# The front of a layer kernel redone: x loaded whole and normed in place, weights split on one engine, and the loop's prologue beside the inverse norms

### What is the reference?

```python
xn = layernorm(x)
# attention: a gated linear recurrence over the tokens of a sequence, 16 heads of 8
q, k, v = silu(xn @ Wq.T), silu(xn @ Wk.T), silu(xn @ Wv.T)
f = log_sigmoid(xn @ Wf.T)
k = k / max(norm(k, per head), 1e-12)
S = exp(f) * S + k[:, None] * v[None, :];  o = q @ S      # token by token
o = layernorm(o * sigmoid(xn @ Wg1.T @ Wg2.T)) * ln_w
attn = o @ Wo.T
# experts: the best 2 of 8, hidden width 512
w = softmax(top2(xn @ Wg + bg))
ffn = sum over the 2 experts e of w_e * (((xn @ W0[e] + b0) * silu(xn @ W1[e] + b1)) @ W2[e] + b2)
out = x + attn + ffn
```

### What does the change do?

All 16 units of x are loaded at once, straight into `xn_all`, and normed there in place, all four tiles by VectorE. The standard deviations are taken in groups of four units by one ScalarE and one VectorE instruction. GpSimd splits the weights alone (the high part by a copy, the low part by a subtraction), two experts ahead of its constants and six behind. The loops of the front are unrolled. The copy of x into the output stands ahead of the stores of normed rows. `front_over` no longer waits for the inverse norms: their reciprocal, transposes, copies and stores come in two parts, the columns of the first two units (128 of 1024) and the rest, and stand among the prologue's projections; the first gathers now wait for `front_over`. The buffers `inv_t` and `ss_t` are no longer aliases of x's old buffer. In the diff "..." marks what is left out.

```diff
-NORM_DVE = 3
+GROUP = 4
...
-        inv_t = x_rows[:, 0:2].rearrange("p m j d -> p (m j d)")
-        ss_t = x_rows[:, 2:4].rearrange("p m j d -> p m (j d)")
...
+            def load_x(u):
+                sp.dma_start(xn_all[:, UT * u:UT * u + UT, 0:D], x_units[u]).then_inc(x_in[u], 16)
+
+            load_x(0)
+            load_x(1)
             for dst, src in FIRST_LOADS:
                 sp.dma_start(dst[:], src).then_inc(proj_in, 16)
-            for u in range(1, 4):
-                load_x(u, u)
+            for u in range(2, UNITS):
+                load_x(u)
...
             load_raw(0)
             load_raw(1)
-            pass_units(1)
-            for dst, src in EARLY_LOADS[6:]:
+            for dst, src in EARLY_LOADS:
                 sp.dma_start(dst[:], src).then_inc(consts_in, 16)
-            for e in range(2):
-                store_split(e)
-                load_raw(e + 2)
-            pass_units(2)
-            for e in range(2, E):
+            for e in range(E):
                 store_split(e)
                 if e + 2 < E:
                     load_raw(e + 2)
+            for i in range(E):
+                n = T // E
+                sp.dma_start(out[n * i:n * i + n], x[n * i:n * i + n]).then_inc(out_began, 16)
...
             load_down(0, 0, load_up(0, 0))
-            sp.wait_ge(inv_ready, 1)
             for i in range(2):
                 sp.wait_ge(k_out[i], 16 * (UNITS // 2))
             sp.wait_ge(table_done, 1)
-            sp.wait_ge(inv_out, 16 * E)
+            sp.wait_ge(ss_done, UNITS)
             sp.sem_inc(front_over, 1)
+
+            inv_tiles = inv_dram.rearrange("h (g t p) -> t h g p", t=E, p=P)
+            sp.wait_ge(inv_t_ready, 1)
+            for t in range(E):
+                sp.dma_start(inv_tiles[t][:, 0], inv_t[H * t:H * t + H, 0:P]).then_inc(inv_first_out, 16)
+            sp.wait_ge(inv_first_out, 16 * E)
             load_keys(0, 0)
             sp.wait_ge(v_out, 16)
             for v in range(HD):
                 load_values(0, v)
+            sp.wait_ge(inv_t_ready, 3)
+            for t in range(E):
+                sp.dma_start(inv_tiles[t][:, 1:E], inv_t[H * t:H * t + H, P:E * P].rearrange("h (g p) -> h g p", p=P)
+                             ).then_inc(inv_out, 16)
+            sp.wait_ge(inv_out, 16 * E)
...
-            def low_weights(e, par):
-                pool.wait_ge(w_hi_ready, e + 1)
-                stand_apart(pool)
-                lo = w_cur[:, par, 2 * HID:4 * HID]
-                hi = w_cur[:, par, 0:2 * HID].bitcast(F32)
-                pool.tensor_tensor(lo, w_raw[:, par].rearrange("p i n -> p (i n)"), hi, ALU.subtract
-                                   ).then_inc(w_split, 1)
-
-            def step_1(u, m, k):
-                n, m1, k1 = back(u, m, k, 1)
-                if exists(n):
-                    pool.wait_ge(rstd_ready, n + 1)
-                    stand_apart(pool)
-                    for j in range(NORM_DVE, UT):
-                        ins = norm_tile(pool, n, m1, j)
-                    ins.then_inc(xn_pool, 1)
-                if m % 2 == 0 and not (isinstance(u, int) and u < 4):
-                    low_weights(2 * (k - 1) + m // 2, m // 2)
-
-            for u in range(UNITS + 4):
-                step_1(u, u % 4, u // 4)
-
 
             pool.memset(ones_b[:], 1.0).then_inc(pool_consts, 1)
             pool.memset(ones_e[:], 1.0).then_inc(pool_consts, 1)
             pool.memset(not_first[:, :, 1:TILES], 1.0).then_inc(pool_consts, 1)
             pool.memset(not_first[:, :, 0:1], 0.0).then_inc(pool_consts, 1)
             pool.memset(zero_b[:], 0.0).then_inc(pool_consts, 1)
+
+            def split_weights(e, par):
+                pool.wait_ge(raw_in[par], 32 * (e // 2 + 1))
+                wait(pool, w_out[par], 16 * (e // 2))
+                lo, hi = w_cur[:, par, 2 * HID:4 * HID], w_cur[:, par, 0:2 * HID]
+                raw = w_raw[:, par].rearrange("p i n -> p (i n)")
+                pool.tensor_copy(hi, raw).then_inc(w_hi_ready, 1)
+                pool.wait_ge(w_hi_ready, e + 1)
+                pool.tensor_tensor(lo, raw, hi.bitcast(F32), ALU.subtract).then_inc(w_split, 1)
+
+            split_weights(0, 0)
+            split_weights(1, 1)
...
+            for e in range(2, E):
+                split_weights(e, e % 2)
...
+            pool.wait_ge(pads_out, 32)
+            pool.wait_ge(front_over, 1)
...
-            def std_of(u, m):
-                act.wait_ge(stats_ready, u + 1)
-                wait(act, rstd_ready, u - 3)
-                act.activation(std[:, m], mean_var[:, m, :, 1], ACT.Sqrt, bias=eps_col[:, 0:1]
+            def std_of(b):
+                act.wait_ge(stats_ready, GROUP * (b + 1))
+                tiles = slice(GROUP * UT * b, GROUP * UT * (b + 1))
+                act.activation(std[:, tiles], mean_var[:, tiles, 1], ACT.Sqrt, bias=eps_col[:, 0:1]
                                ).then_inc(std_ready, 1)
 
-            def high_part(u, par):
+            def high_part(u):
...
-            def high_weights(e, par, n):
-                act.wait_ge(raw_in[par], 32 * (n + 1))
-                wait(act, w_out[par], 16 * n)
-                act.activation(w_cur[:, par, 0:2 * HID], w_raw[:, par].rearrange("p i n -> p (i n)"), ACT.Copy
-                               ).then_inc(w_hi_ready, 1)
-
-            def step_1(u, m, k):
-                if exists(u):
-                    std_of(u, m)
-                if exists(u - 1):
-                    high_part(u - 1, (m - 1) % 2)
-                if exists(u - 2):
-                    logits_row(u - 2, m % 2)
-                if m % 2 == 0 and not (isinstance(u, int) and u < 4):
-                    high_weights(2 * (k - 1) + m // 2, m // 2, k - 1)
-
-            pipeline(act, step_1)
+            for s in range(GROUP, UNITS + GROUP + 5):
+                if s % GROUP == 0 and s <= UNITS:
+                    std_of(s // GROUP - 1)
+                if 0 <= s - GROUP - 3 < UNITS:
+                    high_part(s - GROUP - 3)
+                if 0 <= s - GROUP - 4 < UNITS:
+                    logits_row(s - GROUP - 4)
...
+            act.wait_ge(routed, 1)
+            act.copy(tokens_in[:].rearrange("p q s -> p (q s)"), token_of[:, 0:2 * SUBS]).then_inc(tokens_in_ready, 2)
+            act.activation(probe[:, 1:2], eps_col[:, 0:1], ACT.Sqrt)
             act.wait_ge(ss_ready, 4)
             act.activation(k_len[:], ss[:], ACT.Sqrt).then_inc(len_ready, 1)
...
+            def inverse_columns(i, first, end, turns):
+                act.wait_ge(inv_turned, turns)
+                act.activation(inv_t[:, 512 * i + first:512 * i + end], bank[5 + i][:, first:end], ACT.Copy
+                               ).then_inc(inv_t_ready, 1)
...
             values(0, 0)
+            inverse_columns(0, 0, P, 1)
             decays(0, 0)
             queries(0, 0)
             gates(0, 0)
+            inverse_columns(0, P, 512, 2)
+            inverse_columns(1, 0, 512, 3)
             slot_high_part(0, 0)
...
-            def statistics(u, m, k):
-                dve.wait_ge(x_in[m], 16 * (k + 1))
-                wait(dve, xn_ready, u - 3)
-                wait(dve, xn_pool, u - 3)
+            def statistics(u):
+                dve.wait_ge(x_in[u], 16)
+                wait(dve, stats_ready, u - 1)
                 for j in range(UT):
-                    ins = dve.bn_stats(bn[:, m, j], x_rows[:, m, j])
+                    ins = dve.bn_stats(bn[:, u % 2, j], xn_all[:, UT * u + j, 0:D])
                 ins.then_inc(bn_ready, 1)
 
-            def means(u, m):
+            def means(u):
                 dve.wait_ge(bn_ready, u + 1)
-                stand_apart(dve)
                 for j in range(UT):
-                    ins = dve.bn_aggr(mean_var[:, m, j], bn[:, m, j])
+                    ins = dve.bn_aggr(mean_var[:, UT * u + j], bn[:, u % 2, j])
                 ins.then_inc(stats_ready, 1)
 
-            def inverse_std(u, m):
-                dve.wait_ge(std_ready, u + 1)
-                dve.reciprocal(rstd[:, m], std[:, m]).then_inc(rstd_ready, 1)
-
-            def norm_rows(u, m, k):
-                dve.wait_ge(rstd_ready, u + 1)
-                stand_apart(dve)
-                for j in range(NORM_DVE):
-                    ins = norm_tile(dve, u, m, j)
+            def inverse_std(b):
+                tiles = slice(GROUP * UT * b, GROUP * UT * (b + 1))
+                dve.wait_ge(std_ready, b + 1)
+                dve.reciprocal(rstd[:, tiles], std[:, tiles]).then_inc(rstd_ready, 1)
+
+            def norm_rows(u):
+                dve.wait_ge(rstd_ready, u // GROUP + 1)
+                for j in range(UT):
+                    t = UT * u + j
+                    ins = dve.tensor_scalar(xn_all[:, t, 0:D], xn_all[:, t, 0:D], mean_var[:, t, 0:1],
+                                            rstd[:, t:t + 1], sub, mul)
                 ins.then_inc(xn_ready, 1)
 
-            def low_part(u, par):
```

(148 more changed lines are left out.)

21 lines of the change are left out of this document (1 added, 20 removed).

### What did one profiled run look like?

How to read it: one execution, slowest core, us unless ns; L and a number is a source line. 1 busy time by engine, 2 the same in 40 slices (tenths; PEclk the granted TensorE clock), 3 DMA queues, 4 the chain that set the end, 5 groups by cost and what they waited for, 6 DMA issues and landing times. The chain is left out here.

```text
span 829.7 us, 13090 instructions
## 1 busy us (share of the span) xinstructions
PE 615.3 (74%) x3363; PEld 457.1 (55%) x3364; DVE 596.6 (72%) x1089; ACT 360.2 (43%) x812; POOL 498.0 (60%) x352
## 2 busy tenths in 40 slices
PE   4345666553799879989888778797988878878950
PEld 3223422222577757767566656576866656656840
DVE  7555489681889978898798885878888879773310
ACT  3232447661325444643445434355354543542520
POOL 2323500003268777677777868778777786787884
PEclk9995669895799979999999998889999999999895
DMA  4267529615798877797787886859788687665543
GB/s 125 91 227 253 186 95 289 218 38 153 228 263 214 210 217 183 189 283 168 190 220 180 240 209 142 234 123 274 162 212 232 158 240 192 136 155 130 128 85 31
DMA packets 102780, 151.54 MB, mean 183 GB/s; under 512 B 16610, under 2 KB 62804, under 8 KB 96852
## 3 DMA queue, kind: packets, MB, share of 16 engines
q1 hardware_dynamic: 64084, 118.45, 45.9%
q0 software_dynamic: 34048, 24.24, 20.2%
q10 hardware_dynamic: 4608, 8.39, 2.7%
HBM read 115.10 MB, written 40.13 MB: 187 GB/s over the span
## 5 line engine op out<-in xcount | busy, mean ns | idle before, releaser
L615 POOL DMA_INDIRECT out_rows<-y_rows,tokens_out x144 | 262.2, 1821 | 59.4 <-issue 40.2
L603 POOL DMA_INDIRECT slot_rows<-xn_dram,tokens_in x152 | 178.8, 1176 | 156.2 <-issue 135.8
L772 ACT ACTIVATE gated<-psum,bias_cur 128x512 f32<-128x512 f32 x144 | 99.2, 689 | 224.4 <-PE psum L1221 223.8
L1372 PE MATMUL psum<-w_cur,hidden 128*128 128x128 f32 x1152 | 157.4, 292 | 0.0
L1116 DVE TENSOR_TENSOR_SCAN state<-decay,kv 128x512 f32<-128x512 f32 x128 | 156.1, 1219 | 0.1
L1087 DVE SCALAR_TENSOR_TENSOR hidden<-psum,bias_cur,gated 128x512 f32<-128x512 f32 x144 | 106.3, 738 | 63.2 <-ACT gated L772 56.2
L1372 PEld LDWEIGHTS psum<-w_cur,hidden 128*128 128x128 f32 x1152 | 148.7, 202 | 0.1
L1219 PE MATMUL psum<-xs_hi,w_cur 128*128 128x512 f32 x288 | 125.4, 436 | 5.6 <-issue 3.5
L1220 PE MATMUL psum<-xs_lo,w_cur 128*128 128x512 f32 x288 | 116.2, 403 | 0.0
L1221 PE MATMUL psum<-xs_hi,w_cur 128*128 128x512 f32 x288 | 116.0, 403 | 0.0
L1107 DVE TENSOR_TENSOR kv<-v_wide,k_cur 128x512 f32<-128x512 f32 x128 | 87.6, 684 | 4.9 <-DVE k_cur L1099 2.4
(11 more groups left out here) (149 smaller groups left out, 883.0 us busy)
## 6 DMA issues: line engine op xcount, KB each, us to landing
w_cur<-w_dram SPq DMA_DIRECT2D x37, 1024.0 KB
v_wide<-v_dram SPq DMA_DIRECT2D x128, 256.0 KB, 5.4
w_cur<-in_w SPq DMA_DIRECT2D x37, 256.0 KB
w_dram<-w_cur SPq DMA_DIRECT2D x8, 1024.0 KB, 4.9
xn_dram<-xn_all SPq DMA_DIRECT2D x16, 272.0 KB, 5.0
x_rows<-in_x SPq DMA_DIRECT2D x16, 256.0 KB, 3.1
w_raw<-in_w SPq DMA_DIRECT2D x16, 256.0 KB, 5.3
k_dram<-k_cur ACTq DMA_DIRECT2D x16, 256.0 KB, 2.3
```

What stands on the lines that cost most here:

```text
L603: pool.indirect_dma_start(slot_rows[:, q, s], None, xn_dram, bass.IndirectOffsetOnAxis(tokens_in[:, q, s:s + 1], 0)).then_inc(rows_in[q], 16)
L615: pool.indirect_dma_start(out, bass.IndirectOffsetOnAxis(tokens_out[:, q, s:s + 1], 0), y_rows[:, q, s], None, compute_op=ALU.add).then_in ...
L772: act.activation(gated[:, c % 2], g_ps[c][:, :], ACT.Silu, bias=bias_cur[:, q, HC + c:HC + c + 1]).then_inc(gated_ready, 1)
L1372: ins = pe.matmul(rows_ps, hidden[:, q, c, P * s:P * s + P], w2_cur[:, q, c], start=False, stop=(c == HC - 1))
```

### How long did it take before?

| what | value |
|---|---|
| time, median of 3 | 828.52 us (827.83 to 829.54) |
| the profiled execution's own time | 831.39 us |
| its span | 829.7 us |
| mean granted clock of TensorE | 0.895 |
| busy: PE, VectorE, ScalarE, GpSimd | 615.3, 596.6, 360.2, 498.0 us |
| VectorE in the first 230 us: group `mean_var<-bn` x64 | 6.1 us busy |
| VectorE in the first 230 us: group `logits<-psum,bias_g` x16 | 3.2 us busy |
| VectorE, three norm tiles at 33.78 us, GpSimd idle | 0.86 us |
| VectorE starts its first `kv` product of the loop | 211.84 us |
| 20 to 40 us: GB/s moved, DMA share | 87, 0.29 |
| 40 to 60 us: GB/s moved, DMA share | 247, 0.74 |
| 140 to 160 us: GB/s moved, DMA share | 305, 0.94 |

### What happened to the run time?

Faster: a run takes 5.1% less time than it did.

| | before | after |
|---|---|---|
| time, median | 828.17 us (823.97 to 829.54, 4 runs) | 785.63 us (782.73 to 788.17, 4 runs) |
| ratio | | 0.9493, 95% interval 0.9441 to 0.9546 |
| span of the profiled execution | 829.7 us | 786.4 us |

The kernel became 42.5 us faster; the prediction was 32.5 us. The median lies 0.4 us under the stated range, and the ratio to the kernel before, 0.9493, puts it at 0.9493 x 828.52 = 786.5 us, just inside.

What follows compares the result with a forecast made beforehand. VectorE, or a wait behind it, was taken to end both changed stretches. Terms 27 - 3 + 8 - 1 were given as 31 to 33 us off; 828.5 - 32.5 = 796 us, range 786 to 808.

Steps and rivals of the forecast that it cites:

- the handover: From tokens to first normed keys: shorter reciprocal and no waiting weight loads bring first keys about 8 us earlier.
- the first stretch: Front up to the routing: with VectorE almost closed up, routing starts near 74 us, 27 earlier.
- late counts: After the routing: early keys lose the head start the wait gave them, so counts come late, 3 us back.
- 1 lost behind it: Behind the handover: the second eight stores stand ahead of the next block's weight load, costing perhaps 1 us.
- GpSimd's passes: Front up to the routing: sixteen GpSimd passes slow VectorE's norms, for which 12 us are added.
- the early keys: Keys around the routing: they no longer have the wait's head start, so 3 us are lost.
- about 62 us: VectorE before the routing: 52 us of own work plus about 10 for first load, projections, folded weights and tail.
- weights off ScalarE: Front: ScalarE sat on weight halves until loads came; removing them lets VectorE run almost closed up, within the 27 us.
- The other side: Front: GpSimd's passes and VectorE's norms block each other, one-hots wait for the last weight, 832 us; chance slower 0.04.

### Why was the prediction right in kind and too small?

The main cause of the 42.5 us is that two chains ahead of the loop got shorter: everything up to the routing by 24.9 us (its start went from 101.24 to 76.32 us) and the handover from the table of tokens to the first normed keys by 12.4 us (27.9 to 15.5). With the inverse norms put back ahead of the loop, the kernel took 798.37 us instead of 785.63. A third piece, 3.2 us, came from where the copy of x into the output stands. The loop kept all of it: its first `kv` product is 41.4 us earlier and the end of the span 43.3.

The forecast was 27 us for the first stretch, 3 lost to late counts, 8 for the handover and 1 lost behind it. These terms give 31 us and so 797.5 us; the forecast wrote 31 to 33 and took 32.5. Four terms were off: GpSimd's passes cost more, the early keys lost nothing, the handover gave more, and the one-hot stretch stood in no term. That 24.9 came near 27 does not confirm the reason given for it, as the next part shows.

**The first stretch: 27 us forecast, 24.9 measured.** The prediction said that VectorE's own work would fit into about 62 us and that the rest of its 101 was waiting, "mostly where ScalarE sat on a weight half until its load came". The sum held: without what GpSimd's passes added to the norms the start would be, as an estimate, at 76.3 - 17.7 = 58.6 us. The reason was only half of it. Each row of this ledger differs from the one above by the part named:

| kernel | routing starts | step |
|---|---|---|
| before | 101.24 | |
| all four norm tiles on VectorE | 91.11 | -10.1 |
| x whole and in place, first weight loads, constants and folded weights earlier, loops unrolled | 76.22 | -14.9 |
| deviations in groups, ahead; output weights scaled later | 73.73 | -2.5 |
| weight loads not tied to normed units, halves two steps earlier | 68.18 | -5.5 |
| high half moved from ScalarE to GpSimd (the changed kernel) | 76.32 | +8.1 |

Three kernels with this same front (the changed one, and those with only the inverse norms or only the copy of x put back) started the routing at 76.32, 77.36 and 76.36 us, so a step of 1 us or less would say nothing.

The prediction did not name the first step at all. GpSimd normed the fourth tile behind a 2.35 us subtraction, TensorE could not turn the unit without it, and so VectorE waited 15.7 us for high parts; with the tile on VectorE, 1.2 us. The step that the prediction did name, weights off ScalarE, turned out to delay the routing: with the high halves put back on ScalarE, and all else changed, it started at 68.18 us. The kernel's time was then 785.29 us, the same within the scatter. ScalarE had stood on weight loads because SyncE, in its single order, issued them behind loads of x, which in turn waited for normed units: with the high halves on ScalarE, two steps later, and the weight loads tied to normed units again, ScalarE stood 9.1 us on them. In the kernel before with all tiles on VectorE, ScalarE stood 18.1 us on them and VectorE 16.9 us behind it; with early loads and the same halves on ScalarE, 0.1 us of ScalarE's is left. Within the 14.9 us the waits that shrink are those for deviations, 16.9 to 7.1 us, 2.3 us for GpSimd's constants and 3.7 us for the folded weights; against them stands a new one, 4.6 us for the constants' loads ahead of the scaling of the output weights, which the next row takes away. How the 14.9 us divide between the whole load, the order of the other loads and the unrolling was not run. The depth of the loads by itself is small: with x four units deep in the changed kernel, each load behind the statistics of the unit four earlier, the routing started at 80.10 us, 3.8 later. There no engine that VectorE needs stands on a weight load.

**GpSimd against VectorE's norms: 12 us forecast, 17.7 measured.** Undisturbed, four norms take 1.08 us, so sixteen units 17.3; they took 35.0. With the high halves on ScalarE, eight GpSimd passes instead of sixteen, they took 26.4. That is 1.1 us for each pass. The mechanism was right, the term too small. The Trainium skill, SBUF — State Buffer, section SBUF: two separate sides, says that VectorE and GpSimd share a pair of ports under an exclusive lock, held for a whole instruction, against VectorE operations in a two-port mode or, where the GpSimd operation reads SBUF, with two SBUF inputs. By that rule, the trace agrees: norms stretch from 1.08 to 4.04 us, statistics stay at 276 ns each and the low parts, which read PSUM, at 681 ns.

**The early keys: 3 us back forecast, none lost.** The counts were copied 25.3 us earlier, the routing started 24.9 earlier. The keys had no head start (ScalarE took up the first at 76.90 us, after the routing had started; in the kernel before at 98.73, 2.5 us ahead of it), yet TensorE was done within 0.78 us of being needed.

**The one-hot stretch: not in the sum, 3.2 us.** In the kernel before, the eight copies of x into the output were issued from 141 us on, among ScalarE's stores of keys, and ScalarE stood 4.7 us until one of its stores had landed, VectorE 6.0 us behind it. The change moves the copies to 59 us. With them put back alone, a 4.45 us wait of ScalarE and a 5.78 us wait of VectorE returned and the tokens were written at 154.09 instead of 150.98 us. With the high halves on ScalarE the copies fell among other stores of keys, at 69.66 us, and ScalarE stood on those, 9.0 us in three waits. This could have been read from the diff and the row of ScalarE's wait beforehand. The Trainium skill, DMA: Bandwidth & Descriptors, section Queues, rings and completion order, says that the two issuing engines' queues run on the same 16 DMA engines, and that a semaphore's increment lands only after every earlier write of that DMA engine, across its queues. The trace fits: the stores that waited were small, 256 KB, and had been issued from another queue than the copies. No run separates this rule from the plain rival that the copies' bytes kept the shared engines busy.

**The handover: 8 - 1 us forecast, 12.4 measured.** The prediction named the shorter reciprocal (6.55 to 0.95 us) and the weight loads that no longer wait. These two measured 7.8 us. It took the stores as unchanged and left out the landing, the transposes and the copies. With the inverse norms put back ahead of the loop, the stretch was 28.2 us again. From the traces, between the written tokens and the first normed keys: 5.6 us by the reciprocal; 1.5 by the issue of eight stores of one block each (5.15 to 3.61 us); about 2.2 since the four loads of the first block's weights are issued ahead of the chain (from the last store's issue to the keys' load it was 201.01 - 197.40 = 3.6 us, now 162.36 - 160.99 = 1.4); 2.2 since keys and inverse norms land 4.1 us after the load is issued and not 6.4; and 1 by shorter transposes and copies. The 1 us charged for the second eight stores did not show: they are issued from 168.81 us on, and from its first `kv` product to its end the loop is 1.9 us faster, not slower. No run has these stores alone taken away.

**The other side.** The forecast way to a slower kernel, one-hots waiting for GpSimd's last weight, did not come: GpSimd's last pass began at 56.53 us, the first one-hots at 101.25.

### What carries over to other kernels?

When an engine in a step loop waits, ask of the load it waits for why it was issued so late: here early loads took ScalarE's waits for weights down to 0.1 us, while moving the work to GpSimd started the routing 8.1 us later. A share of work given to GpSimd is cheap only if nothing that VectorE needs stands behind it in GpSimd's order: the fourth tile of each unit held the whole front back by 10.1 us. For a chain between two stages, count every link (width of the operation, size of the stores, what else SyncE issues between, landing time), since here one change shortened five; and look where bulk copies are issued relative to small stores that an engine waits for.

### What did the runs show of the hardware that was not expected?

- One GpSimd pass over 128x1024 cost VectorE's norms about 1.1 us whatever it was: eight subtractions of 2.35 us cost 26.4 - 17.3 = 9.1 us, eight casts of 1.05 us beside them another 8.6.
- The same lock stretches other operations with two SBUF inputs. With the last weight pass falling into the routing, one product took 2.87 us where its neighbours take 0.69; timeline of VectorE in the run with the high halves on ScalarE and weight loads tied to normed units. GpSimd's pass began at 75.55 us:

```profile
74.85 0.69 DVE L958 TENSOR_TENSOR eq<-logits,top 128x512 f32<-128x512 f32 x1
75.58 2.87 DVE L959 TENSOR_TENSOR cand<-eq,rank_c 128x512 f32<-128x512 f32 x1
```

- TensorE's granted clock hardly mattered in the front. Over the first 100 us it was 0.97 in the changed kernel and 0.76 in the one with only the inverse norms put back ahead of the loop, and the routing started at 76.32 and 77.36 us. Busy time by stretch, in this order, changed kernel first:

```profile
0.00:100.00 100.00, 57.68 (x223) 35.25 (x224) 87.69 (x271) 34.49 (x59) 30.17 (x32) 0.97 0.74 247
```

```profile
0.00:100.00 100.00, 63.10 (x223) 40.02 (x224) 84.26 (x268) 34.36 (x59) 30.19 (x32) 0.76 0.74 246
```

The columns are PE, PEld, VectorE, ScalarE and GpSimd busy with their instructions, the clock, the DMA share and GB/s.
